# Local attention: the exponentials head by head from the score banks, with the row sums taken by the same instructions

**Profiler page.** The page is one execution under the profiler, slowest core; times in us unless marked ns, Lnnn a source line. Parts: engine busy times, 40 slices in busy tenths (PEclk is TensorE's granted clock), DMA queues, the critical chain, the costliest instruction groups (busy, mean ns, idle before and its releaser), DMA issues. The chain is left out here.

```text
span 8103.2 us, 223748 instructions
## 1 busy us (share of the span) xinstructions
PE 6511.8 (80%) x85450; PEld 4397.1 (54%) x85450; DVE 4907.9 (61%) x8552; ACT 3509.7 (43%) x5692; POOL 2973.3 (37%) x1869
## 2 busy tenths in 40 slices
PE   7999997539978767588778877887788778877886
PEld 4666665327745556455545554565455545545653
DVE  4888883451255532378637764775478558837773
ACT  4888883113344410145424542553255335524542
POOL 0000000000010011178617853784378358717770
PEclk7999997769979955599979997998799889989997
DMA  3000000000000000022212221221222122212221
GB/s 127 19 18 18 19 18 16 2 21 0 0 9 2 2 4 0 29 64 67 63 44 64 67 56 50 66 68 49 55 66 66 48 63 67 65 48 65 65 63 35
DMA packets 382417, 338.31 MB, mean 42 GB/s; under 512 B 175677, under 2 KB 268774, under 8 KB 380390
## 3 DMA queue, kind: packets, MB, share of 16 engines
q1 hardware_dynamic: 382054, 333.25, 15.8%
HBM read 82.11 MB, written 50.34 MB: 16 GB/s over the span
## 5 line engine op out<-in xcount | busy, mean ns | idle before, releaser
L2206 PE MATMUL loc_p_w<-loc_wqkv,loc_sT 128*128 128x512 f32 x2304 | 1209.6, 634 | 31.2 <-DVE loc_part L2331 29.9
L2525 POOL TENSOR_TENSOR loc_rot<-loc_rot,loc_part 128x512 f32<-128x512 f32 x768 | 976.2, 1283 | 604.0 <-DVE loc_part L2331 602.8
L2533 POOL TENSOR_TENSOR loc_rnorm<-loc_floor,minus_half 128x16 f32<-128x16 f32 x384 | 1118.1, 2912 | 214.8 <-DVE loc_floor L2344 191.0
L2329 DVE TENSOR_TENSOR loc_rot<-loc_p_w,loc_table 128x512 f32<-128x512 f32 x768 | 526.6, 686 | 621.4 <-ACT loc_square L2440 596.8
L496 DVE CUSTOM_DVE_ANT_0 att_biased<-att_p_s,time_bias 128x1024 f32<-128x1024 f32 x512 | 625.5, 1222 | 176.3 <-PE att_p_s L428 99.5
L546 ACT ACTIVATE att_probs<-att_biased,att_least 128x1024 f32<-128x1024 f32 x512 | 590.6, 1153 | 180.2 <-DVE att_least L496 170.5
L2440 ACT ACTIVATE loc_square<-loc_p_w 128x512 f32<-128x512 f32 x768 | 460.4, 599 | 446.0 <-PE loc_p_w L2206 442.4
L437 PE MATMUL att_p_t<-ident,att_probs 128*128 128x128 f32 x4096 | 565.2, 276 | 26.8 <-DVE att_pT L504 14.8
L437 PEld LDWEIGHTS att_p_t<-ident,att_probs 128*128 128x128 f32 x4096 | 469.5, 141 | 168.6 <-issue 59.5
L2206 PEld LDWEIGHTS loc_p_w<-loc_wqkv,loc_sT 128*128 128x128 f32 x2304 | 378.7, 198 | 304.4 <-ACT loc_v L2448 118.2
L2331 DVE TENSOR_TENSOR loc_part<-loc_p_w,loc_table 128x512 f32<-128x512 f32 x768 | 521.8, 679 | 0.0
(11 more groups left out here) (410 smaller groups left out, 12893.7 us busy)
## 6 DMA issues: line engine op xcount, KB each, us to landing
loc_vw<-loc_v SPq DMA_DIRECT2D x3060, 64.0 KB
loc_slot<-mirror SPq DMA_DIRECT2D x384, 32.0 KB, 1.7
mirror<-x_tok SPq DMA_DIRECT2D x192, 64.0 KB
gff_slot<-mirror SPq DMA_DIRECT2D x96, 128.0 KB, 2.4
mirror<-x_tok SPq DMA_DIRECT2D x48, 256.0 KB, 2.3
q_terms<-prj_parts SPq DMA_DIRECT2D x24, 384.0 KB, 3.2
att_q<-q_terms SPq DMA_DIRECT2D x64, 144.0 KB
att_k<-k_terms SPq DMA_DIRECT2D x64, 144.0 KB
```

Source lines behind the costliest of these rows:

```text
L2206: pe.matmul(p_w[n % 2][:], sT[:, s, :], wqkv[:, m * CH:(m + 1) * CH], start=True, stop=True).then_inc(s_w, 1)
L2329: dve.tensor_tensor(rot[:, m], x, cos.to_broadcast([P, HH, LOCAL_DH]), ALU.mult)
L2525: pool.tensor_tensor(rot[:, m], rot[:, m], part[:, m], ALU.add).then_inc(s_add, 1)
L2533: pool.tensor_tensor(rnorm[:, half], floor_[:, half], g.minus_half[:, 0:LOCAL_HEADS], ALU.pow).then_inc(s_pow, 1)
```

**Old kernel.**

| what | before |
|---|---|
| median of 3 runs | 8077.7 us |
| the profiled execution, its own time | 8105.0 us |
| its span in the trace | 8103.2 us |
| TensorE matmuls busy, whole span | 6511.8 us (80%) |
| VectorE busy, whole span | 4907.9 us (61%) |
| ScalarE busy, whole span | 3509.7 us (43%) |
| GpSimd busy, whole span | 2973.3 us (37%) |
| inside a layer of local attention (5250 to 5400 us of the span, 150 us): matmuls | 132.49 us |
| the same stretch: VectorE, ScalarE, GpSimd | 121.22, 76.64, 122.99 us |
| the same stretch: granted TensorE clock | 0.99 |

**Reference program.**

```python
HEADS = 16; DIM_HEAD = 64; WINDOW = 32; DEPTH = 6
def local_attention(q, k, v):                       # windows of 32 queries, each sees its own and the previous window
    ...
    sim = jnp.einsum('bhwie,bhwje->bhwij', bq, bk2) * QK_SCALE
    sim = jnp.where(mask, -jnp.finfo(sim.dtype).max, sim)
    attn = jax.nn.softmax(sim, -1)
    out = jnp.einsum('bhwij,bhwje->bhwie', attn, bv2)
    return out.reshape(b, h, n, d)
...
for i in range(DEPTH):
    x = attn_layer(shift_tokens(x), Wqkv[i], q_scale[i], k_scale[i], Wo[i]) + x
    x = ffn_layer(shift_tokens(x), ln_g[i], ln_b[i], W1[i], b1[i], W2[i], b2[i]) + x
```

**Change tried.** The exponentials read the score banks in PSUM themselves, one instruction of 128 x 64 for each head, 16 for a tile instead of 2. The bias of each is the negated row maximum, which the maximum instruction now writes negated, and each also writes its row sum. The subtraction (and its tile `diff`) and the row-sum instruction on VectorE are gone; the reciprocal reads the sums that ScalarE wrote. The waits follow the new users of the buffers.

```diff
                 def centre(t):
+                    dve.wait_ge(s_s, t + 1)
                     for h in range(2):
-                        if h == 0:
-                            dve.wait_ge(s_s, t + 1)
                         scored = p_s[h][:].rearrange("p (a k) -> p a k", k=SPAN)
-                        dve.tensor_reduce(top[:, h, :], scored, AX.X, ALU.max).then_inc(s_max, 1)
-                        dve.wait_ge(s_max, t * 2 + (h + 1))
                         if not first(t):
                             dve.wait_ge(s_exp, t * 2 - 1 + h)
-                        dve.tensor_tensor(diff[:, h], scored, across(top[:, h, :], SPAN), ALU.subtract).then_inc(s_sub, 1)
+                        dve.tensor_reduce(top[:, h, :], scored, AX.X, ALU.max, negate=True).then_inc(s_max, 1)
 
                 def shares(t):
                     dve.wait_ge(s_exp, t * 2 + 2)
-                    dve.tensor_reduce(total[:].rearrange("p a h -> p (a h)"), probs[:].rearrange("p a h k -> p (a h) k"), AX.X, ALU.add)\
-                       .then_inc(s_sum, 1)
-                    dve.wait_ge(s_sum, t + 1)
+                    if not first(t):
+                        dve.wait_ge(s_norm, t * 2)
                     dve.reciprocal(share[:], total[:]).then_inc(s_share, 1)
...
                 def exponentials(t):
                     if not first(t):
                         act.wait_ge(s_full[1], use(1, "PT", t - 1) + 1)
-                        act.wait_ge(s_sum, t)
+                        act.wait_ge(s_share, t)
                     for h in range(2):
-                        act.wait_ge(s_sub, t * 2 + (h + 1))
-                        act.activation(probs[:, :, h, :], diff[:, h], ACT.Exp).then_inc(s_exp, 1)
+                        act.wait_ge(s_max, t * 2 + (h + 1))
+                        for pair in range(PAIRS):
+                            ins = act.activation(probs[:, pair, h, :], p_s[h][:, pair * SPAN:(pair + 1) * SPAN], ACT.Exp,
+                                                 bias=top[:, h, pair:pair + 1], accum_out=total[:, pair, h:h + 1])
+                        ins.then_inc(s_exp, 1)
```

More of the change, by code:

```diff
@@ L2054, in local_attention @@
         top = ph.sb("top", [P, 2, PAIRS])
-        diff = ph.sb("diff", [P, 2, PAIRS, SPAN])
         probs = ph.sb("probs", [P, PAIRS, 2, SPAN])
@@ L2069, in local_attention @@
         s_red, s_floor, s_pow, s_kn, s_qn, s_kp = (ph.sem(n) for n in ("red", "floor", "pow", "kn", "qn", "kp"))
-        s_s, s_max, s_sub, s_exp, s_sum, s_share = (ph.sem(n) for n in ("s", "max", "sub", "exp", "sum", "share"))
+        s_s, s_max, s_exp, s_share = (ph.sem(n) for n in ("s", "max", "exp", "share"))
         s_pv, s_norm, s_st, s_go, s_kept = (ph.sem(n) for n in ("pv", "norm", "st", "go", "kept_set"))
@@ L2227, in scores @@
                     if not first(t):
-                        pe.wait_ge(s_sub, t * 2)
+                        pe.wait_ge(s_exp, t * 2)
                     later = ((t & 7) + 7) >> 3
```

**Forecast.** The prediction took ScalarE's exponentials, for which TensorE waits, to bound the tile. 3.15 us more a tile over 192 tiles is +605 us, on 8077.7 about 8680 us, 8 times in 10 between 8400 and 9000 us.

**After the run.** New time over old: 1.1099, so slower.

| what | before | after |
|---|---|---|
| median of 4 runs each, same chip | 8084.8 us | 8970.5 us (8966.4 to 8974.3) |
| ratio, 95% interval | | 1.1099 (1.1076 to 1.1122) |
| span of the profiled execution | 8103.2 us | 8966.3 us |
| granted TensorE clock, whole span | 0.874 | 0.838 |
| VectorE busy | 4907.9 us | 4406.6 us |

The change made the kernel 11% slower, 885.7 us or 4.6 us for each of the 192 tiles. VectorE lost 501 us of work and the kernel got nothing for it.

A forecast was written before the change was run, and what follows sets the result against it.

The forecast's parts named there:

- ScalarE's order was to be on the path, and VectorE not: In each 17.25 us tile, two squares, the copy and the exponentials set the pace; VectorE's relief of about 2.6 us is off it.
- All of the longer exponentials was to appear as wait: TensorE's 1.94 us wait ahead of the probabilities' transposes grows by the whole 3.15 us a tile.
- 0.27 us a head and 3.15 us more a tile: Sixteen ScalarE exponentials at 0.27 us each (0.18 to 0.37), 4.3 us a tile, replace two taking 1.15 us together.
- A clock that falls in the longer waits would add to it.: TensorE's clock falling in its longer waits would add time beyond the forecast; no size was given.
- The strongest way to the other side: VectorE paces the tile and hides the exponentials: 2.6 us a tile off, minus 500 us, about 7580 us; chance of faster 0.04.
- 0.37 us a head: Upper end for each 128 x 64 ScalarE exponential with its row sum, giving about 9000 us.

**Why the prediction was right, and where its sum fell short.**

The kernel went from 8084.8 to 8970.5 us. The prediction was 8680 us with a range of 8400 to 9000 us: the direction and the mechanism held, and the increase, 886 us, came out half as large again as the central 602 us.

- ScalarE's order was to be on the path, and VectorE not. Right. The main cause of the loss is that sixteen small exponentials and their sixteen accumulator reads hold ScalarE for 4.86 us a tile where two large exponentials held it for 1.15 us, and TensorE waits for them at the head of its chain: its wait grew from 1.94 to 5.64 us. Shown twice: the kernel before with nothing but 3.6 us a tile of unused ScalarE copies put ahead of its exponentials took 8949.1 us, a ratio of 1.1045 to the change's 1.1099; and with VectorE's relief alone (two large exponentials straight from the banks, no centring and no row sums) the kernel took 8043.3 us, a ratio of 0.9975 with an interval that holds 1, and the tiles still came every 17.26 us.
- All of the longer exponentials was to appear as wait, as nothing behind it has a wait in which it could vanish. Right within a tile: 3.71 us more of exponentials gave 3.70 us more of wait. Over the kernel 45.6 us were given back ahead of the keys' transposes.
- 0.27 us a head and 3.15 us more a tile were the size of the term. Mis-sized by a little: 0.29 us between starts, and 3.71 us more a tile. This is 0.56 x 192 = about 107 us of the 290 us between the central figure and the measurement. The 0.29 us is now split: the kernel without the reads took 3.39 us for its sixteen, and the one with neither bias nor reads 1.98 us, so a plain instruction of 128 x 64 costs about 0.1 us (estimate: 0.29 less the two parts that follow), the per-partition bias 0.09 us more, and the read 0.09 us more.
- "A clock that falls in the longer waits would add to it." Named, but put at nothing in the central sum, and this is the larger miss: with the measured 3.71 us a tile and no such term the sum gives 8077.7 + 192 x 3.71 = 8790 us, still 180 us short. In a tile read closely, TensorE came back after 5.64 us of idleness at a granted clock of 0.50 and its transposes took 1.97 us; behind the 1.94 us of a tile before, the clock stayed at 1.00 and they took 1.09 us. Over the tiles of the whole stage the transposes of the keys that follow were slow (over 1.5 us for eight) in 67 of 188 before and in 184 of 188 after. Filling the wait with four unused matmuls, and changing nothing else, took the kernel from 8970.5 to 8743.4 us, its ratio from 1.1099 to 1.0808, and the slow ones to 61 of 191.
- The strongest way to the other side was that VectorE paces the tile, about 7580 us. Refuted by the kernel with VectorE's relief alone.

That the time still fell inside the range was partly luck. The top of 9000 us stood for 0.37 us a head, which did not come; the clock, for which the range had no term of its own, took up that room.

In the two traces, the longer wait ahead of the probabilities' transposes is 700.0 us, slower matmuls are 221.4 us, and 45.6 us came back ahead of the keys' transposes.

**What to carry to other kernels.**

Before work moves from a busier engine to a less busy one, ask which of the two TensorE waits for: here the engine with 43% busy time was on the path and the one with 61% was not. Folding a per-row subtraction and a row sum into ScalarE's instructions costs one instruction for each value of the bias: here 4.86 us for sixteen of 64 columns with bias and sum, against 1.15 us for the same 1024 columns in two wide instructions. Whether it pays with longer rows, or where ScalarE has slack at that place, no run here shows. When a change lengthens a wait of TensorE, add the cost of the slower clock behind the wait: here 227 us on top of the 659 us that were left when the wait was filled with matmuls, about a third.

**What the runs showed of the hardware.**

- The row sum of a ScalarE instruction is read by a second instruction, which held the engine for 0.09 us (sixteen exponentials took 4.86 us with these reads and 3.39 us without, when VectorE had the sums to do). The per-partition bias cost 0.09 us more each (3.39 us for sixteen with it, 1.98 us without).
- The profile's durations of back-to-back small ScalarE instructions grew along the sixteen exponentials of a tile, from 0.32 to 0.42 us, while their starts stayed 0.29 us apart; here the starts give the cost.
- TensorE's granted clock was at 0.50 after a wait of 5.64 us and at 1.00 after one of 1.94 us, each in one tile read closely. With a wait of 2.77 us (sixteen exponentials with neither bias nor read) it was at 0.50 only from the second group of transposes on. How often the transposes of the keys, the second group behind the wait, were slow went with the wait: 67 of 188 tiles with a mean wait of 1.9 us, 107 of 192 with one of 2.7 us, 184 of 188 with one of 5.5 us. Four unused matmuls in the long wait were worth 227 us.
